# Graph network in one program: basis mixes placed inside other products of the preparation, and segment flags spread by matmuls

## The edit

Mixes are put between the column products: one mix behind the first count, two inside the weighing, and four inside each of the two orderings, with the later node tiles left with fewer. The loops over columns are written out where they were hardware loops. The flags are found where the sorted keys lie: matmuls with shift matrices bring each row's predecessor, VectorE compares, TensorE turns the flags, VectorE lays them on a diagonal (zero elsewhere), and matmuls with a matrix of ones copy them to all 128 partitions in parts of up to 512 columns, which VectorE copies to `same_run`. The stores and the broadcast loads of the keys are gone.

```diff
-MIX_D, MIX_S, MIX_PLACE = 5, 10, 12
-TILES_BY = {"D": 34, "S": 42, "ids": 48}
+MIX_EARLY, MIX_D, MIX_S, MIX_PLACE, MIX_ORDER = 4, 6, 10, 12, 4
+TILES_BY = {"D": 34, "S": 42, "ids": 48, "flags": 50, "runs": 54}

-def over_columns(pe, product):
-    for t in range(8):
-        product(t, t == 0, False)
-    with pe.Fori(1, ET // 8 - 1) as i:
-        for m in range(8):
-            product(8 * i + m, False, False)
-    for t in range(ET - 8, ET):
-        last = product(t, False, t == ET - 1)
+def over_columns(product, between=None):
+    for t in range(ET):
+        last = product(t, t == 0, t == ET - 1)
+        if between and t % 8 == 7 and t < ET - 1:
+            between(t // 8)
     return last

# mixes_by(c), for c of 20 and above
+            beside = MIX_ORDER * sum(c + 1 >= TILES_BY[d] for d in "DS")
+            rest = 2 * CHUNKS - MIX_PLACE - ET // 2 - 2 * MIX_ORDER
+            return MIX_PLACE + ET // 2 + (c + 1 - ET // 2) * rest // (NODE_STEPS - ET // 2) + beside

# VectorE
+            dve.wait_ge(pe_steps, NEIGHBOURS)
+            for d, at in (("D", 128), ("S", 256)):
+                follows[d] = (ps_look["D"][:, at:at + count] == sorted_f[d][:, 0, 0:count])
...
+            dve.wait_ge(pe_steps, TURNED)
+            for d, at in (("D", 0), ("S", 128)):
+                    spread_out[d], ps_run[0:count, at:at + 128].unsqueeze(1).broadcast_to([count, count, 128]),
+                    P.ident[0:count, 0:count].unsqueeze(2).broadcast_to([count, count, 128]), ALU.mult))
+            for n, (d, at, size) in enumerate(FLAG_PARTS):
+                dve.wait_ge(flags_spread, n + 1)
+                nc.vector.tensor_copy(tag[d].same_run[:, at:at + size], FLAG_BANKS[n % 4][:, 0:size]).then_inc(flags_kept, 1)
-            dve.wait_ge(flags_loaded, 32)
-                link(nc.vector.tensor_tensor(tag[d].same_run[:, 0:m], ids[:, 1:m + 1], ids[:, 0:m], ALU.is_equal))

# GpSimd's queue
-                    pool.dma_start(seg_dram[d][1:].rearrange("(h l) -> h l", l=128), idsT[d][0:tag[d].tiles, :])\
-                        .then_inc(stored, 16)
-                    pool.dma_start(ids_f[d][:, 0:m], seg_dram[d].partition_broadcast(128)).then_inc(flags_loaded, 16)

# TensorE
             count("D")
+            pe.wait_ge(factors_loaded, 2 * QUARTERS * RELATIONS * 16)
+            mix(0)
             pe.wait_ge(dve_steps, mark["weighted one-hots"])
-            over_columns(pe, weigh).then_inc(pe_steps, 1)
-            pe.wait_ge(factors_loaded, 2 * QUARTERS * RELATIONS * 16)
-            for k in range(MIX_D):
+            over_columns(weigh, lambda b: mix(1 + b // 2) if b % 2 else None).then_inc(pe_steps, 1)
+            for k in range(MIX_EARLY - 1, MIX_D):
                 mix(k)
             count("S")
...
-                over_columns(pe, order).then_inc(pe_steps, 1)
+                first = mixes_by(at[0] - 1) - MIX_ORDER
+                over_columns(order, lambda b: mix(first + b)).then_inc(pe_steps, 1)
             tiles_until(TILES_BY["ids"])
...
-            nc.tensor.transpose(ps_run[0:D_TILES, 0:128], sorted_f["D"][:, 0, 0:D_TILES], P.ident[:, :])
-            nc.tensor.transpose(ps_run[0:S_TILES, 128:256], sorted_f["S"][:, 0, :], P.ident[:, :]).then_inc(pe_steps, 1)
+                nc.tensor.matmul(ps_look["D"][:, into:into + count_], to_prev[:, :], sorted_f[d][:, 0, 0:count_], start=True, stop=False)
+                last = nc.tensor.matmul(ps_look["D"][:, into + 1:into + count_], to_last[:, :], sorted_f[d][:, 0, 0:count_ - 1],
+                                        start=False, stop=True)
+            tiles_until(TILES_BY["flags"])
+            pe.wait_ge(dve_steps, mark["follows"])
+            nc.tensor.transpose(ps_run[0:D_TILES, 0:128], follows["D"][:, :], P.ident[:, :])
+            nc.tensor.transpose(ps_run[0:S_TILES, 128:256], follows["S"][:, :], P.ident[:, :]).then_inc(pe_steps, 1)
# spread_flags, from node tile 54 on, four parts behind a tile
+                    nc.tensor.matmul(FLAG_BANKS[n % 4][:, 0:size], ones_bf[0:tag[d].tiles, :],
+                                     spread_out[d][:, first:first + size // 128, :].rearrange("p t l -> p (t l)"),
+                                     start=True, stop=True).then_inc(flags_spread, 1)
```

More of the change, by code:

```diff
@@ L45, in prepare @@
     tag = {"D": P.D, "S": P.S}
-    seg_dram = {d: nc.dram_tensor(f"prep_ids_{d}", [tag[d].tiles * 128 + 1], F32).ap() for d in "DS"}
     part = {"D": slice(0, NODE_COLS), "S": slice(NODE_COLS, 3 * NODE_COLS)}
@@ L80, in prepare @@
         down_112 = sb("down_112", [128, 128])
+        to_prev = sb("to_prev", [128, 128])
+        to_last = sb("to_last", [128, 128])
+        ones_bf = sb("ones_bf", [S_TILES, 128], BF16)
+        follows = {d: sb(f"follows_{d}", [128, tag[d].tiles]) for d in "DS"}
         trash_i = sb("trash_i", [128, S_TILES], I32)
@@ L113, in prepare @@
         mask = sb("mask", [128, NODE_COLS])
-        idsT = {d: sb(f"idsT_{d}", [S_TILES, 128]) for d in "DS"}
-        minus7 = sb("minus7", [1, 1])
         minus_half = sb("minus_half", [128, NODE_COLS])
@@ L128, in prepare @@
                     for a in (oh_loT["D"], oh_loT["S"], same_or_place.rearrange("p t c -> p (t c)"))]
-        ids_f = {d: key_bc[d][:, :].bitcast(F32) for d in "DS"}
+        spread_out = {d: key_bc[d][0:tag[d].tiles, :].bitcast(BF16)[:, 0:tag[d].tiles * 128]
+                      .rearrange("p (t l) -> p t l", l=128) for d in "DS"}
         xT, W1_sb = sb("xT1", [128, 2, DM]), sb("W1_sb", [128, 4, DH])
@@ L158, in prepare @@
         lookup_read = sem("lookup_read")
-        stored, flags_loaded = sem("prep_stored"), sem("flags_loaded")
+        flags_spread, flags_kept = sem("flags_spread"), sem("flags_kept")
         W1_loaded = sem("W1_loaded")
@@ L169, in mixes_by @@
                 return MIX_PLACE + c + 1
-            return MIX_PLACE + ET // 2 + (c + 1 - ET // 2) * (2 * CHUNKS - MIX_PLACE - ET // 2) // (NODE_STEPS - ET // 2)
-        RAW, COUNT_D, WEIGHED, COUNT_S, PREFIX, SHIFTED, ORDER_D, ORDER_S, TURNED = range(1, 10)
+            beside = MIX_ORDER * sum(c + 1 >= TILES_BY[d] for d in "DS")
+            rest = 2 * CHUNKS - MIX_PLACE - ET // 2 - 2 * MIX_ORDER
+            return MIX_PLACE + ET // 2 + (c + 1 - ET // 2) * rest // (NODE_STEPS - ET // 2) + beside
+        RAW, COUNT_D, WEIGHED, COUNT_S, PREFIX, SHIFTED, ORDER_D, ORDER_S, NEIGHBOURS, TURNED = range(1, 11)
+        FLAG_PARTS = [(d, at, min(512, tag[d].tiles * 128 - at)) for d in "DS" for at in range(0, tag[d].tiles * 128, 512)]
+        FLAG_BANKS = [ps_look["D"], ps_look["S"], ps_sort, ps_tot]
         def rows_of(array, c):
@@ L201, in _ @@
             link(nc.vector.memset(ones_wide[:, :], 1.0))
-            dve.wait_ge(pool_made, 7)
+            link(nc.vector.memset(ones_bf[:, :], 1.0))
+            dve.wait_ge(pool_made, 6)
             link(nc.vector.tensor_copy(iota[:, :], iota_i[:, :]))
@@ L211, in _ @@
             link(nc.vector.tensor_scalar(below[:, :], iota[:, 0:128], lane[:, 0:1], None, ALU.is_gt))
-            for shift, by in ((to_next, -1.0), (to_first, 127.0), (up_16, -16.0), (down_112, 112.0)):
+            for shift, by in ((to_next, -1.0), (to_first, 127.0), (up_16, -16.0), (down_112, 112.0),
+                              (to_prev, 1.0), (to_last, -127.0)):
                 mark["shifts"] = link(nc.vector.tensor_scalar(shift[:, :], iota[:, 0:128], lane[:, 0:1], by, ALU.subtract, ALU.is_equal))
@@ L261, in _ @@
             mark["prefix"] = link(nc.vector.tensor_tensor(runsum[:, :], runsum[:, :], total[:, :], ALU.subtract))
-            dve.wait_ge(pool_made, 8)
+            dve.wait_ge(pool_made, 7)
             mark["inverse root"] = link(nc.vector.tensor_tensor(node_f[:, 1, :], degree[:, :], mask[:, :], ALU.mult))
@@ L374, in _ @@
                     link(nc.vector.tensor_copy(P.weights[:, :], sorted_f[d][:, 2, 0:count]))
-            dve.wait_ge(pe_steps, TURNED)
-            link(nc.vector.tensor_copy(idsT["D"][0:D_TILES, :], ps_run[0:D_TILES, 0:128]))
-            mark["transposed"] = link(nc.vector.tensor_copy(idsT["S"][:, :], ps_run[0:S_TILES, 128:256]))
+            dve.wait_ge(pe_steps, NEIGHBOURS)
+            for d, at in (("D", 128), ("S", 256)):
+                count = tag[d].tiles
+                mark["follows"] = link(nc.vector.tensor_tensor(follows[d][:, :], ps_look["D"][:, at:at + count],
+                                                               sorted_f[d][:, 0, 0:count], ALU.is_equal))
             ids = sorted_f["S"][:, 0, 0:S_TILES]
@@ L387, in _ @@
             link(nc.vector.tensor_tensor(P.scatter[:, :], end_row[:, :], trash[:, :], ALU.add))
-            dve.wait_ge(flags_loaded, 32)
+            dve.wait_ge(pe_steps, TURNED)
+            for d, at in (("D", 0), ("S", 128)):
+                count = tag[d].tiles
+                mark["spread " + d] = link(nc.vector.tensor_tensor(
+                    spread_out[d], ps_run[0:count, at:at + 128].unsqueeze(1).broadcast_to([count, count, 128]),
```

(45 more changed lines are left out.)

## The computation

```python
# layer 0 (graph convolution; W1 is 512 x 256)
h    = x @ W1
deg  = segment_sum(w, dst)                      # edge weights and one self-loop a node
dinv = where(deg > 0, rsqrt(deg), 0)
out  = segment_sum(h[src] * (dinv[src] * w * dinv[dst])[:, None], dst)

# layer 1 (two relations, 30 bases, 512 x 512), twice
w_r = einsum('rb,bio->rio', att, basis)         # the mix
msg = where(edge_type == 0, gate0 * x[col] @ w_r[0], gate1 * x[col] @ w_r[1])
agg = segment_sum(msg, row)

# layers 2 and 3: attention over the edges, softmax by receiver; mean over the edges of a receiver
```

## The kernel as it stood

| | before |
|---|---|
| time, median of 3 runs | 2883.6 us (2881.72 to 2887.21) |
| profiled execution, its own time | 2886.64 us |
| its span | 2884.8 us |
| TensorE busy | 2270.4 us (79%) |
| VectorE busy | 1851.2 us (64%) |
| ScalarE busy | 1344.9 us (47%) |
| GpSimd busy | 1107.8 us (38%) |
| mean granted TensorE clock | 0.878 |

### Its profile

One profiled execution on the slowest core, in us unless ns is written; L12 is line 12 of the kernel. 1 busy time (PEld: TensorE's weight loads), 2 busy tenths in 40 slices (PEclk: granted clock), 3 DMA queues, 4 the chain that ended last, 5 costly groups with the idle time before them and its releaser, 6 DMA issues. The chain is left out here.

```text
span 2884.8 us, 47495 instructions
## 1 busy us (share of the span) xinstructions
PE 2270.4 (79%) x11332; PEld 1768.9 (61%) x11332; DVE 1851.2 (64%) x4463; ACT 1344.9 (47%) x2443; POOL 1107.8 (38%) x1259
## 2 busy tenths in 40 slices
PE   4678876403799998997969996999999500699998
PEld 2355543202588886876858885888888400587886
DVE  7349011576677775877846664666666577666887
ACT  0222323402577776554635553444444333335776
POOL 2001112576555553776721112111111277324665
PEclk9798988555799999998989998999999855799999
DMA  7998897676566665787867773222222399546887
GB/s 215 232 247 216 221 289 230 198 215 191 176 202 199 198 198 192 144 141 143 157 188 244 244 235 110 88 81 80 85 82 67 109 361 349 191 159 218 272 266 229
DMA packets 294545, 552.64 MB, mean 192 GB/s; under 512 B 42182, under 2 KB 105610, under 8 KB 286138
## 3 DMA queue, kind: packets, MB, share of 16 engines
q1 hardware_dynamic: 232970, 408.45, 45.5%
q0 software_dynamic: 56832, 137.54, 19.9%
q10 hardware_dynamic: 4656, 5.64, 0.7%
HBM read 395.21 MB, written 183.18 MB: 201 GB/s over the span
## 5 line engine op out<-in xcount | busy, mean ns | idle before, releaser
L1245 PE MATMUL pM<-w_hi,xT_hi 128*128 128x512 f32 (+1 forms) x1606 | 674.7, 420 | 8.2 <-DVE rT_lo L1626 6.2
L1248 PE MATMUL pM<-w_hi,xT_lo 128*128 128x512 f32 (+1 forms) x1606 | 636.1, 396 | 0.0
L1247 PE MATMUL pM<-w_lo,xT_hi 128*128 128x512 f32 (+1 forms) x1606 | 635.2, 396 | 0.0
L1138 POOL DMA_INDIRECT rows<-rows_r,last_D x316 | 344.3, 1090 | 212.4 <-DMA rows_r<-rows 125.1
L1248 PEld LDWEIGHTS pM<-w_hi,xT_lo 128*128 128x128 f32 x1606 | 305.8, 190 | 72.5
L1245 PEld LDWEIGHTS pM<-w_hi,xT_hi 128*128 128x128 f32 x1606 | 306.3, 191 | 69.6 <-DVE rT_lo L1626 7.0
L1233 PE MATMUL pT<-ident,rows 128*128 128x128 f32 x1112 | 163.6, 276 | 234.3 <-DMA rows<-rows_x,gather_D 191.2
L1208 POOL TENSOR_TENSOR rstd<-ve,half 128x1 f32<-128x1 f32 x316 | 207.9, 658 | 352.1 <-DVE ve L1709 350.3
L1247 PEld LDWEIGHTS pM<-w_lo,xT_hi 128*128 128x128 f32 x1606 | 307.8, 192 | 52.7
L1501 ACT ACTIVATE rows<-y,nb,rstd 128x512 f32<-128x512 f32 x316 | 254.2, 806 | 120.5 <-DMA rows_x<-rows 66.5
L1233 PEld LDWEIGHTS pT<-ident,rows 128*128 128x128 f32 x1112 | 136.9, 143 | 261.9 <-issue 235.5
(11 more groups left out here) (307 smaller groups left out, 4654.1 us busy)
## 6 DMA issues: line engine op xcount, KB each, us to landing
rows<-rows_x SPq DMA_DIRECT2D x316, 256.0 KB, 4.2
bases<-in_L_gnn_basis_dram SPq DMA_DIRECT2D x64, 960.0 KB, 10.6
rows_x<-rows SPq DMA_DIRECT2D x237, 256.0 KB
rows_r<-rows SPq DMA_DIRECT2D x80, 256.0 KB
low_bc<-in_x_dram SPq DMA_DIRECT2D x79, 256.0 KB, 11.0
rows<-in_x_dram SPq DMA_DIRECT2D x79, 256.0 KB, 2.9
rows_a<-rows SPq DMA_DIRECT2D x79, 256.0 KB, 2.7
rows<-rows_a SPq DMA_DIRECT2D x79, 256.0 KB, 2.7
```

The lines of the kernel that those rows point to most:

```text
L1138: pool.indirect_dma_start(out=tile[:, ring.slot(p, step), 0:width], out_offset=None, in_=source, in_offset=bass.IndirectOffsetOnAxis(ap=ta ...
L1245: nc.tensor.matmul(dst[:, 0:width], hi[:, at], high_w(k), start=begin and k == 0, stop=False, skip_group_check=not begin)
L1247: nc.tensor.matmul(dst[:, 0:width], hi[:, at], low_w(k), start=False, stop=False, skip_group_check=not begin)
L1248: last = nc.tensor.matmul(dst[:, 0:width], lo[:, at], high_w(k), start=False, stop=k == k_tiles - 1, skip_group_check=not begin)
```

## On the chip

The kernel now needs 1.0% less time.

The changed kernel takes 2854.1 us (median of 4 runs, 2850.2 to 2857.0) against 2883.5 us before: a ratio of 0.9895, with a 95% interval of 0.9878 to 0.9913. The profiled execution took 2856.05 us, with a span of 2854.2 us.

A forecast was written before the change was run, and what follows sets the result against it. The prediction took the DMA stream of basis matrices and node tiles to bound the preparation, the first 471 us or so of 2884.8. Its terms, 9 + 10 + 16 - 2 = 33 us, gave 2850 us, range 2832 to 2868.

The forecast's parts named there:

- First step: Preparation, 20 to 60 us: a mix after the first count and two inside the weighing recover about 9 of 15 us idle DMA.
- Second step: Ordering products, DMA share 0.49 in 280 to 300 us: eight mixes inside them recover about 10 us.
- its way to a slower kernel: Preparation: mixes stall weighing and ordering on basis loads, VectorE starts late, flags' matmuls lie on TensorE's path; 2893 us, slower 0.03.
- Third step: Flags' trip through memory: its 5.4 MB spread takes 17 us of DMA time; ones-matmuls replace it, about 16 us come back.
- The cost of 2 us: TensorE: 21 wide matmuls and a few small ones take some 4 us, partly in its own gaps; 2 us in the sum.

## Looking back

### Why the prediction was right in number and wrong in its parts

The forecast was 2850 us (2832 to 2868) from three gains and a small cost, 33 us in all; 29.4 us came. The direction and the range held. The sum did not: one part was about right, one had the wrong sign, one was credited to the wrong cause, and the largest had no term. So the hit was in part luck.

- **What made the kernel faster.** The main cause is that the column loops were written out. That alone, with no mix moved and the flags still going through memory, took 2856.1 us against 2884.7 us on the same chip (ratio 0.9890), as much as the whole change; the profiles place 19.9 us of it in the preparation, and the rest, in layers whose code is the same, stays unexplained. In the old loops three ordering products took 0.5 us a column with addresses from registers, 0.14 us without; the two orderings of the sort, where `order` places the values, shrank from 27.3 us to 8.3 us, and the weighing from 14.9 us to 6.8 us. The forecast read the idle DMA of the orderings (share 0.49 in 280 to 300 us) as "no mix stands here" and passed over a TensorE that was itself slow: 18.26 of 20 us busy there, at a granted clock of 0.82. Busy was taken for full speed.
- **First step: a mix right after the first count and two in the weighing recover 9 us.** The first mix did start 9.7 us earlier, and the idle DMA time of 20 to 60 us fell from 15.0 to 6.8 us. But with the loops written out alone the first mix started 8.2 us earlier and that idle time fell to 6.6 us, because the weighing was shorter; and the early mix waited 12.2 us for its coefficients. A gain of 9 us is neither shown nor excluded: with loops and flags changed and no mix moved the ratio was 0.9870 (0.9826 to 0.9914), with the early mixes added 0.9847 (0.9820 to 0.9873), each against the kernel before on its own chip.
- **Second step: eight mixes in the orderings recover 10 us.** It had the wrong sign. Without them the changed kernel took 2839.5 us in place of 2854.1 us, so they cost about 14.6 us. They stretch the orderings from 8.4 us to 36.6 us, with 12.9 us of waits for basis loads in that part, and return 13.7 us later. The step looked at the idle share of the DMA and not at the time that a load takes to land (9.8 us) when only two buffers are ahead of TensorE. The forecast did name this stall, but only as its way to a slower kernel (2893 us, with a chance of 0.03), and put nothing of it into the sum.
- **Third step: the broadcast of the keys, 5.4 MB, costs 16 us.** Its size was about right: the flags by matmuls alone, with loops and mixes as before, gave 13.4 us (2871.3 us against 2884.7 us), and from tile 48 to the last node tile 115.1 us in place of 127.6 us. That VectorE's 42 us wait was off the path also held: its last comparison began at 393.0 us, the last node tile at 469.8 us. That bytes carry some of the gain is shown by the kernel before with its broadcast cut to 16 of 128 partitions (2869.2 us against 2879.2 us, ratio 0.9963); that they carry all of it is not shown.
- **The cost of 2 us** for the matmuls with a matrix of ones, which copy the flags to all partitions, was not isolated. In the changed kernel TensorE is busy for all of 360 to 380 us, where most of them run.

In the changed kernel, then, the written-out loops and the removed broadcast brought some 43 us by the medians (2836.1 us with these two alone, against 2879.2 us on that chip; the interval of the ratio reaches from 25 to 50 us), and the mixes inside the orderings took about 14.6 us back. The two errors, a missing gain and a wrong sign, cancelled in the forecast.

### What to carry to other kernels

When a diff changes the form of a loop to make room for something, cost the form by itself: compare the spacing of the same instruction inside and outside the loop in the trace. The holes in the DMA stream here were closed by letting the consumer reach its next buffer sooner; work that waits for loads, put into a part that waited for none, moved the wait onto TensorE (more than two buffers were not tried). And a forecast that lands should still be taken apart, since the best versions here (2839.5 us and 2836.1 us, on two chips) have only a part of the change.

### What the runs showed of the hardware

- Matmuls whose addresses came from registers started about 0.17 us apart in the loop (three in 0.5 us), the same ones written out 0.046 us apart (three in 0.14 us). Loop and registers were not separated.
- TensorE's granted clock fell in the slow loop: the mean of ordering D was 0.70, and products behind the loop, at 0.50, started 0.25 us a column apart, 1.8 times what those ahead of it took at 1.00. With the loops written out it stayed at 1.00 in this ordering. The Trainium skill, TensorE: Matmul & The Clock Gate, Part 1, ties the clock to how busy the array has lately been; the trace agrees.
- A broadcast to 16 partitions moved an eighth of the bytes of that to 128 and took 15.0 us to land in place of 26.9 us, both beside other loads.
